# Whole-row first gathers, held weight splits and a moved dense product in a fused recommendation tower

### What does this kernel compute?

```python
e = stack([tbl_f[ids[:, f]] for f in range(8)], axis=1)            # (1024, 8, 1024)
x_not = e[:, not_idx]                                               # two fields
t = tanh(relu(x_not @ Wn1 + bn1) @ Wn2 + bn2)
iv = e.at[:, not_idx, :].set(t)
def pair_fuse(pairs, W1, b1, W2, b2):                               # W1 is (2048, 1024)
    v = concatenate([iv[:, pairs[:, 0]], iv[:, pairs[:, 1]]], axis=-1)
    return relu(v @ W1 + b1) @ W2 + b2
z = (and_out.sum(1) + or_out.sum(1) + einsum('bfh,f->bh', iv, remaining)) / count   # two "and" pairs, one "or" pair
h = relu(concatenate([z, dense_ctx], axis=1) @ W_top1 + b_top1)     # W_top1 is (1040, 512)
y = relu(h @ W_top2 + b_top2) @ W_top3                              # (1024, 1)
```

### Which lines change?

Each of the two "not" fields is gathered as a whole row of 4 KB for each partition, in two gathers, in place of four gathers of half rows; the indices are one copy in place of two scalings, and one semaphore a row takes the place of two. Chunk 1 of the weights waits until both gathers have been issued, and chunks 2 and 3 wait for nothing further, where before chunks 1, 2 and 3 waited for one, three and four gathers. `SPLIT_HOLDS` gets two more pairs: by step 62 only chunks up to 64 are split (before, up to 66), and by step 65 only up to 67. The dense product (`dense_sb`, `w_dense_sb`), which opened the accumulator of the first top layer, now comes in the middle of its four chunks, and the first chunk opens the accumulator.

```diff
--- before.py
+++ after.py
@@ -62,7 +62,7 @@
 
 SPLIT_AHEAD = 2
 
-ROWS_FIRST = {1: 1, 2: 3, 3: 4}
+ROWS_FIRST = {1: 2}
 
 
 
@@ -83,7 +83,7 @@
 
 
 
-SPLIT_HOLDS = ((60, 63), (64, 67))
+SPLIT_HOLDS = ((60, 63), (62, 65), (64, 67), (65, 68))
 
 
 def split_until(c):
@@ -268,7 +268,7 @@
         picked = sb("picked", [P, NOTS, F])
         quarter_f = sb("quarter_f", [P, GROUPS, F])
         idx_f = sb("idx_f", [P, NOTS])
-        idx = sb("idx", [P, 2, NOTS], I32)
+        idx = sb("idx", [P, NOTS], I32)
         is_not = sb("is_not", [P, F])
         other = sb("other", [P, F])
         first_use = sb("first_use", [P, F])
@@ -311,7 +311,7 @@
         not_ready = sem("not_ready")
         slots_ready = sem("slots_ready")
         sides_ready = sem("sides_ready")
-        not_gathered = [[sem(f"not_gathered{i}{h}") for h in range(2)] for i in range(NOTS)]
+        not_gathered = [sem(f"not_gathered{i}") for i in range(NOTS)]
         gathered = [sem(f"gathered{slot}") for slot in range(SLOTS)]
         turned = sem("turned")
         not_gathers = sem("not_gathers")
@@ -433,13 +433,10 @@
         @block.gpsimd
         def _(pool):
 
-            table_halves = table.rearrange("r (q c) -> (r q) c", q=2)
             pool.wait_ge(not_ready, 1)
-            for h in range(2):
-                for i in range(NOTS):
-                    nc.gpsimd.indirect_dma_start(not_rows[:, i, h * HALF:(h + 1) * HALF], None, table_halves,
-                                                 bass.IndirectOffsetOnAxis(idx[:, h, i:i + 1], 0),
-                                                 engine_sem=not_gathers).then_inc(not_gathered[i][h], 16)
+            for i in range(NOTS):
+                nc.gpsimd.indirect_dma_start(not_rows[:, i, :], None, table, bass.IndirectOffsetOnAxis(idx[:, i:i + 1], 0),
+                                             engine_sem=not_gathers).then_inc(not_gathered[i], 16)
 
             pool.wait_ge(slots_ready, 1)
             quarters = table.rearrange("r (q c) -> (r q) c", q=Q)
@@ -469,7 +466,7 @@
                 if kind == "not":
 
                     first, width = span(t)
-                    pe.wait_ge(not_gathered[i][first // HALF], 16)
+                    pe.wait_ge(not_gathered[i], 16)
                     rows = not_rows[:, i, first:first + width]
                 else:
 
@@ -568,11 +565,12 @@
                 first, last = (branch, kk) == (0, 0), (branch, kk) == (1, KC - 1)
                 chunk(C_Z + n, [((("and", "or")[branch], 0), kk, A_Z + half, first, last)])
 
-            pe.wait_ge(top_in, 16 * TOP_LOADS)
-            open_acc(A_T1)
-            nc.tensor.matmul(acc(A_T1), dense_sb[:], w_dense_sb[:], start=True, stop=False)
             for kk in range(KC):
-                chunk(C_T1 + kk, [(("z", 0), kk, A_T1, False, kk == KC - 1)])
+                if kk == KC // 2:
+
+                    pe.wait_ge(top_in, 16 * TOP_LOADS)
+                    nc.tensor.matmul(acc(A_T1), dense_sb[:], w_dense_sb[:], start=False, stop=False)
+                chunk(C_T1 + kk, [(("z", 0), kk, A_T1, kk == 0, kk == KC - 1)])
 
             pe.wait_ge(setup, 1)
             open_acc(A_T2)
@@ -719,8 +717,7 @@
             step(V.tensor_tensor(onehot[:], over(fields, 2, [P, F, F]), over(iota, 1, [P, F, F]), ALU.is_equal))
             step(V.tensor_tensor(picked[:], onehot[:, 0:NOTS, :], over(row_f[:], 1, [P, NOTS, F]), ALU.mult))
             step(V.tensor_reduce(idx_f[:], picked[:], AX.X, ALU.add))
-            V.tensor_scalar(idx[:, 0, :], idx_f[:], 2.0, None, ALU.mult)
-            V.tensor_scalar(idx[:, 1, :], idx_f[:], 2.0, 1.0, ALU.mult, ALU.add).then_inc(not_ready, 1)
+            V.tensor_copy(idx[:], idx_f[:]).then_inc(not_ready, 1)
 
 
             V.scalar_tensor_tensor(out=quarter_f[:], in0=group_ids, scalar=float(Q),
```

### What did one profiled run look like?

The page is one execution under the profiler, slowest core; times in us unless marked ns, Lnnn a source line. Parts: engine busy times, 40 slices in busy tenths (PEclk is TensorE's granted clock), DMA queues, the critical chain, the costliest instruction groups (busy, mean ns, idle before and its releaser), DMA issues.

```text
span 170.7 us, 2169 instructions; the slowest of 8 cores (166.6 to 170.7 us)
## 1 busy us (share of the span) xinstructions
PE 159.3 (93%) x704; PEld 125.5 (74%) x704; DVE 134.1 (79%) x179; ACT 97.8 (57%) x136; POOL 39.2 (23%) x36
## 2 busy tenths in 40 slices
PE   6929999999999999999999999999999999996694
PEld 2327878888888888878878888888888887882563
DVE  4925489897995697659978899999897997986812
ACT  3223396164737973698044497750963966875530
POOL 1820078800722600686008500000000000000000
PEclk9996999999999999999999999999999999999999
DMA  3899999999767899978883869899979999991000
GB/s 47 233 247 306 356 336 256 299 322 325 227 194 190 258 257 304 354 228 215 282 256 132 274 210 281 257 315 291 333 191 316 313 302 348 331 367 57 0 0 4
DMA packets 12515, 41.87 MB, mean 245 GB/s; under 512 B 2100, under 2 KB 2375, under 8 KB 12504
## 3 DMA queue, kind: packets, MB, share of 16 engines
q1 hardware_dynamic: 10840, 37.01, 68.7%
q0 software_dynamic: 1664, 4.72, 10.4%
HBM read 41.72 MB, written 0.00 MB: 244 GB/s over the span
## 4 chain that ended last, share of the span: by engine, by line
PE 65%; DVE 15%; DMA 9%; ACT 6%; issue 4%; ACTq 0%; DVEq 0%
PE psum L509 59%; DVE w_hl L786 11%; DMA not_rows<-in_table,idx 4%; DMA w_raw<-in_weights 4%; PE psum L485 4%; ACT w_hl L617 4%; ACT x_hl L631 1%; DMA small_i<-in_small 1%; PE psum L588 1%; DVE not_rows L874 1%; DVE not_rows L885 1%; DVE row_buf L847 0%; ACT row_buf L643 0%; PE psum L579 0%; DVE turned_sum L837 0%
## 5 line engine op out<-in xcount | busy, mean ns | idle before, releaser
L509 PE MATMUL psum<-w_hl,x_hl 128*128 128x512 f32 x600 | 142.8, 395 | 4.0 <-ACT x_hl L631 3.3
L509 PEld LDWEIGHTS psum<-w_hl,x_hl 128*128 128x128 f32 x600 | 111.7, 189 | 30.2 <-issue 4.0
L786 DVE TENSOR_TENSOR w_hl<-w_raw,w_hl 128x1024 fp32r<-128x1024 f32 x69 | 81.9, 1218 | 9.0 <-ACT w_hl L617 8.7
L617 ACT ACTIVATE w_hl<-w_raw 128x1024 fp32r<-128x1024 f32 x69 | 69.8, 1055 | 10.2 <-DMA w_raw<-in_weights 9.4
L459 POOL DMA_INDIRECT iv<-in_table,quarter_idx x28 | 34.0, 1216 | 52.6 <-PE psum L485 37.1
L631 ACT ACTIVATE x_hl<-iv 128x512 fp32r x12 | 7.3, 634 | 13.0 <-DVE iv L853 12.8
L803 DVE TENSOR_TENSOR x_hl<-psum,x_hl 128x256 fp32r<-128x256 f32 (+1 forms) x10 | 5.1, 527 | 11.3 <-ACT x_hl L631 10.1
L643 ACT ACTIVATE row_buf<-psum 128x512 f32<-128x512 f32 (+1 forms) x15 | 7.4, 535 | 10.5 <-PE psum L509 10.5
L803 DVE TENSOR_TENSOR x_hl<-iv,x_hl 128x512 fp32r<-128x512 f32 x12 | 8.0, 686 | 4.8 <-ACT x_hl L631 4.8
L631 ACT ACTIVATE x_hl<-turned_sum 128x512 fp32r<-128x512 f32 x6 | 3.7, 634 | 12.9 <-DVE turned_sum L837 12.9
L631 ACT ACTIVATE x_hl<-psum 128x256 fp32r<-128x256 f32 (+1 forms) x10 | 4.5, 467 | 10.2 <-PE psum L485 10.2
(11 more groups left out here) (66 smaller groups left out, 32.8 us busy)
## 6 DMA issues: line engine op xcount, KB each, us to landing
w_raw<-in_weights SPq DMA_DIRECT2D x69, 512.0 KB, 6.7
bias_row<-in_bias_a SPq DMA_DIRECT2D x1, 512.0 KB, 7.8
iv<-in_table,quarter_idx POOLq DMA_INDIRECT x28, 5.2
w_top_sb<-in_w_top SPq DMA_DIRECT2D x1, 128.0 KB
ident<-in_identity SPq DMA_DIRECT2D x1, 64.0 KB, 4.8
not_rows<-in_table,idx POOLq DMA_INDIRECT x4, 7.7
small_i<-in_small SPq DMA_DIRECT2D x1, 43.5 KB, 1.9
w_dense_sb<-in_w_dense SPq DMA_DIRECT2D x1, 34.0 KB
```

The source lines that it names most:

```text
L509: mm = nc.tensor.matmul(acc(a), x_hl[:, X_OF[key], x, k * P:(k + 1) * P], w_hl[:, c % HL_RING, w, cols], start=start and x == 0 and t == 0 ...
L617: nc.scalar.activation(w_hl[:, c % HL_RING, 0, :], w_raw[:, c % RAW_RING, :], ACT.Copy).then_inc(w_hi, 1)
L786: V.tensor_tensor(w_hl[:, c % HL_RING, 1, :], w_raw[:, c % RAW_RING, :], w_hl[:, c % HL_RING, 0, :], ALU.subtract).then_inc(w_lo, 1)
```

### What were the times without the change?

| | us |
|---|---|
| median of 3 runs | 172.56 |
| lowest, highest | 171.44, 188.03 |
| the profiled execution | 172.46 |
| its span on the slowest core (core 5) | 170.7 |
| spans of the other cores | 166.6 to 169.4 |
| PE busy (share of span) | 159.3 (93%) |
| DVE busy | 134.1 (79%) |
| ACT busy | 97.8 (57%) |

### What was expected?

The prediction took TensorE to bound the kernel except at the two ends, where it waits. Gains of 2.0 us at the end and 0.2 at the front, from 172.56, gave 170.4 us, range 168.8 to 172.3.

### Faster or slower?

Slower: a run takes 0.97% more time than it did.

The changed kernel took 173.49 us as the median of seven runs (173.25 to 174.53), against 172.12 us for the kernel before; the ratio is 1.0097, with a 95% interval of 1.006 to 1.0133. By the ratio it is slower by about 1.7 us. Now and then an execution of any of these kernels falls into a slower state at a lower granted clock (one of the kernel before took 188.03 us); ratios and intervals are taken from the others alone, so a ratio is not the quotient of the two medians. The profiled execution took 174.17 us, with a span of 172.4 us on its slowest core (core 7), the others between 168.4 and 171.3.

The account below looks back on a forecast made before the run.

Parts of the forecast that it names:

- The tail: Last stage: with weight splits held, z's addition and splits come earlier, x_hl near 159.6 in place of 161.65; 2.0 us gained.
- the dense matmuls: Last stage, top product: moved ahead of the third chunk, these 1.12 us fill a gap there and cost nothing.
- The front: Start of the kernel, gathers and first weight chunks: 0.2 us gained, as half of any gain may be lost on late weights.
- The first row: Front, first gather, now double the bytes: should land between 10.2 and 11.8, where the gather ended at 11.16.
- Weight chunk 1: Front, second weight chunk: issued 1.2 us later, split ahead of the second row's values; landing up to 1.5 us later harms little.
- The slack: Front, ScalarE's split of the second weight chunk, taken at 12.29 before: room for a landing up to 1.5 us later.
- the sum: Whole kernel: 2.0 us gained at the end and 0.2 at the front, from 172.56, gives 170.4 us.
- The strongest way to the other side: First row 1 us later, second weight chunk holds next splits 2 us, a late chunk eats the tail's gain: 175.6 us.

### Why was the prediction wrong?

The prediction gave 170.4 us, faster by about 2.2 us, and the kernel came out slower: ratio 1.0097, about 1.7 us, from 172.12 to 173.49 us. The main cause is the new front, which costs about 3.0 us: with the gathers and the order of the loads put back as they were and everything else of the change kept, the kernel ran at 0.9923 of the time before. In the changed kernel the second weight chunk (chunk 1) landed 2.2 to 3.9 us later on the four cores whose traces show both landings, and the second row's first product, which by the fixed list of splits waits for it, began 1.8 us later in the median core.

**The tail, said to gain 2.0 us, was right.** It was argued that VectorE adds z behind weight splits that TensorE doesn't need yet, and that holding them lets the addition and the splits of z come earlier. The stretch from z's first transposes to the store went from 17.9 to 15.9 us in the median core. In whole runs the new tail behind the old front (held splits and moved dense product) was worth 0.8% (1.3 us, 0.7 to 2.0), and the held splits with nothing else 1.2% (2.0 us, 1.2 to 2.9). That the dense matmuls cost nothing in their new place was right too, but they had delayed nothing that counts in their old one: left there, the tail still took 15.9 us, since the third chunk of the top product waits for the second half of z either way.

**The front, said to gain 0.2 us, was the step that failed.** Three parts of it can be judged:

- The first row "should land between 10.2 and 11.8". That was right for core 5, whose rows had been read: its transposes began at 10.84, and on the other cores between 8.4 and 10.8. The median went from 10.5 to 9.9 us, which is less than two kernels with one and the same front differ by (1.2 us). It had no worth, as the next product was not ready.
- Weight chunk 1 was said to come later by its later issue, 1.2 us, and up to 1.5 us of delay to do little harm. It came later by 2.7 us (taken by ScalarE at 14.3 us in place of 11.6, medians), as its flight grew as well, from between 5.3 and 6.7 us (cores 4 to 7) to between 7.7 and 8.6 us (cores 1 to 7; the traces have no landing for the other cores): the packets of two whole rows, 1 MB, were on the DMA engines ahead of it or beside it. The prediction moved the issue and kept the flight, on engines that the profile shows full.
- The slack was smaller than on the core that had been read. ScalarE splits chunk 1 ahead of the second row's values in its fixed list, and in the changed kernel the second row's first product began 1.37 to 1.38 us after ScalarE took chunk 1, on all eight cores. In the kernel before it began 1.9 to 2.7 us after it on six cores, so these had 0.5 to 1.3 us to spare. Only cores 0 and 5, whose first product ran in part at the lower clock and made what follows late, had 1.7 and 2.1 us. The prediction read core 5, where ScalarE took chunk 1 at 12.29 and the second row's turn came late:

```profile
14.63 1.05 PE L485 MATMUL psum<-ident,not_rows 128*128 128x128 f32 x4
...
15.73 1.78 PE L509 MATMUL psum<-w_hl,x_hl 128*128 128x512 f32 x6
```

On that core the delay did no harm (in the changed kernel ScalarE took chunk 1 at 14.02, and the product began at 15.39); in the median core 0.9 us of slack met a delay of 2.7 us, and the product came 1.8 us later. Moving the second row's value splits ahead of the chunk's, and nothing else, brought the kernel from 1.0097 to 1.0013, 1.4 us.

**What the sum left out was the clock.** The second row's product began 1.8 us later (15.7 in place of 13.9), but the transposes ahead of the third weight chunk's product 3.3 us later (21.9 in place of 18.6). Between 12 and 16 us core 7 had 0.80 us of matmul work where it had had 3.75, and from 16 to 20 us it was granted 0.50 of full speed, so 1.2 GHz and not 2.4. Six matmuls took 2.93 us in place of 1.64, and twelve 4.22 in place of 3.03. On six of the eight cores the transposes or products behind the gap ran at that level for a time, and on two (0 and 4) they didn't; before, the low level showed on two (0 and 5). With two filler matmuls put into the gap the stretch behind it shrank by 1.4 us, but the whole gained only 0.4%, which the intervals don't tell from nothing. The Trainium skill, "TensorE: Matmul & The Clock Gate", Part 1, describes a clock that is low by default and is released by activity, at one of two levels; the granted 0.50 after the gap and the durations agree.

**Why whole rows are dearer than half rows.** The second row's first product needs weight chunks 0 and 1, of 0.5 MB each, and the first halves of two rows. As half rows these are 0.5 MB together, and as whole rows 1 MB. The engines moved 224 to 283 GB/s between 8 and 16 us on core 7; 0.5 MB at that rate is 1.8 to 2.3 us, and the product came 1.8 us later. That is an estimate that fits, and two runs stand behind it. With half-row gathers back and the new order of loads kept, the ratio was 0.9983, so 2.0 us went with the whole rows and the remaining 1.0 us with the order of loads (for the latter the intervals of the two runs overlap a little). And with chunk 1 issued behind the first whole-row gather only, the ratio was 1.0126, no better: chunk 1 then delayed the first row, turned at 12.7 us in place of 9.9, and the second row behind it. The Trainium skill, "DMA: Bandwidth & Descriptors", Queues, rings and completion order, has it that a DMA engine takes turns between the queues that have work for it. The trace agrees in so far as the weight chunk, issued earlier on SyncE's queue, was paid for by the gather on GpSimd's, 2.8 us in the median.

The strongest way to the other side was named as the second weight chunk holding the next splits, with the first row 1 us late. Its first half is what happened; the first row was not late, and the tail kept its gain, so the time came out at 173.49 and not at the 175.6 us given for it. The rows that had been read showed when ScalarE took chunk 1, on one core, but neither its issue nor its flight, and so the range ended at 172.3 us.

What stays open is how much of the 3.0 us is the clock and how much the wait alone. The second product's own delay, 1.8 us, and the slower stretch behind it, 1.5 us, come from one execution of each kernel, and the run with the filler didn't settle their shares in whole runs. The 3.0 us also set two ratios against each other that come from separate sets of runs, each with its own runs of the kernel before; by their intervals it is an estimate of 2.1 to 3.9 us.

### What carries over to other kernels?

Where the DMA engines are full, count the bytes that must land before each of the first products, and not only the one that comes first: here a first row that came no later was worth nothing, and 0.5 MB more ahead of the second product cost about 2 us. A transfer that is put behind others can get a longer flight beside its later issue (here 7.7 to 8.6 us in place of 5.3 to 6.7), and what stands behind its use in an engine's fixed list inherits both, even where it doesn't need the data; the list order was worth 1.4 us here with no change to any transfer. When a change has two ends, try them apart: the held splits alone ran at 0.988 of the time before, and were hidden by the front. And read a slack on every core before counting on it: the slowest core had 2.1 us, six others 0.5 to 1.3.

### What did the runs show of the hardware?

- A gather is slowed by a weight load beside it. A whole row of 512 KB a core was turned at 9.9 us in the median with chunk 1 issued behind both gathers, and at 12.7 us with chunk 1 issued behind the first of them: a transfer on another queue, issued about 1.2 us earlier, delayed it by 2.8 us.
- TensorE was idle for 1.5 to 4.7 us in all between the first row's product and the second's, some 11 to 17 us into the changed kernel. On six of eight cores matmuls at 1.2 GHz followed, as far as beyond 20 us on core 7 (granted 0.65 between 20 and 24 us); a product that was 1.8 us late thus cost about 1.5 us once more behind it, in the medians.
- Two kernels with the same instructions up to the last stage differed by 1.1 us, in the median of the cores, in when the rows for the third weight chunk were turned (19.0 and 17.9 us), and their first rows by 1.2 us (10.6 and 9.4); a difference of this size at the front can't be read from one execution of each.
